# Decoder layer with per-sequence experts: the second feed-forward bias is loaded by SyncE and added by GpSimd instead of being multiplied in on TensorE

**Profiler page.** One profiled execution on the slowest core, in us unless ns is written; L12 is line 12 of the kernel. 1 busy time (PEld: TensorE's weight loads), 2 busy tenths in 40 slices (PEclk: granted clock), 3 DMA queues, 4 the chain that ended last, 5 costly groups with the idle time before them and its releaser, 6 DMA issues.

```text
span 305.5 us, 12028 instructions
## 1 busy us (share of the span) xinstructions
PE 276.8 (91%) x4744; PEld 232.4 (76%) x4744; DVE 233.3 (76%) x663; ACT 197.9 (65%) x425; POOL 105.4 (35%) x170
## 2 busy tenths in 40 slices
PE   8995897999999998999899999999999798989893
PEld 8974786797878787977797789768886677867671
DVE  0648486888788979897979797979797987475873
ACT  2775574576657666766667665757674947698654
POOL 4005221533343325232532344243424233112535
PEclk9999999999999999999999999999999999999999
DMA  6960038000100010001000100010000001521311
GB/s 216 176 159 2 2 111 231 22 2 19 46 1 0 17 43 2 0 17 43 0 0 17 43 0 0 17 43 0 0 17 17 2 2 41 205 107 45 136 48 53
DMA packets 18441, 14.53 MB, mean 48 GB/s; under 512 B 5640, under 2 KB 15920, under 8 KB 18416
## 3 DMA queue, kind: packets, MB, share of 16 engines
q1 hardware_dynamic: 17008, 13.25, 15.0%
q10 hardware_dynamic: 1280, 0.75, 1.1%
q0 software_dynamic: 128, 0.20, 0.2%
HBM read 8.94 MB, written 1.57 MB: 34 GB/s over the span
## 4 chain that ended last, share of the span: by engine, by line
PE 62%; issue 11%; DVE 10%; DMA 6%; ACT 4%; POOL 4%; SPq 1%; DVEq 0%; ACTq 0%; POOLq 0%
PE TR L1248 9%; PE AV L1018 7%; PE AV L1019 5%; PE AV L1020 5%; PE G L1092 4%; PE G L1026 4%; PE AV L1221 3%; PE SC L1071 3%; PE TR L1283 3%; PE TR L1026 3%; DMA rel_scratch<-rel 3%; DMA wsel<-w 2%; PE SC L1295 2%; PE G L1103 2%; DVE mx L695 2%
## 5 line engine op out<-in xcount | busy, mean ns | idle before, releaser
L574 POOL TENSOR_TENSOR p<-s,rc 128x512 f32<-128x512 f32 x32 | 33.4, 1045 | 41.6 <-DVE rc L677 41.6
L321 ACT ACTIVATE Y<-AV 128x512 f32<-128x512 f32 x48 | 28.6, 598 | 20.3 <-PE AV L1020 19.1
L1248 PE MATMUL TR<-wo,at 128*64 128x128 f32 x512 | 31.8, 276 | 2.9 <-issue 2.2
L598 POOL TENSOR_TENSOR rs<-ve,half 128x1 f32<-128x1 f32 x16 | 8.8, 552 | 68.0 <-DVE ve L841 68.0
L1248 PEld LDWEIGHTS TR<-wo,at 128*64 128x64 f32 x512 | 27.8, 137 | 5.7 <-issue 3.5
L565 POOL TENSOR_TENSOR kbd<-ktb,headmask 128x256 f32<-128x256 f32 x32 | 19.0, 616 | 32.7 <-DVE s L700 32.7
L1018 PE MATMUL AV<-xhi,whi 128*128 128x256 f32 x96 | 29.9, 312 | 0.1
L401 ACT ACTIVATE pt<-TR 128x512 f32<-128x512 f32 x32 | 17.5, 595 | 17.8 <-PE TR L1026 17.8
L1019 PE MATMUL AV<-xlo,whi 128*128 128x256 f32 x96 | 26.8, 280 | 0.0
L1020 PE MATMUL AV<-xhi,wlo 128*128 128x256 f32 x96 | 26.8, 279 | 0.0
L326 ACT ACTIVATE V<-AV 128x512 f32<-128x512 f32 x23 | 13.7, 597 | 13.5 <-PE AV L1020 12.8
(11 more groups left out here) (195 smaller groups left out, 752.4 us busy)
## 6 DMA issues: line engine op xcount, KB each, us to landing
wsel<-w SPq DMA_DIRECT2D x14, 257.0 KB, 2.5
xt_in<-in_xT SPq DMA_DIRECT2D x7, 192.0 KB, 2.4
ctxt<-in_ctxT SPq DMA_DIRECT2D x8, 128.0 KB, 2.3
xk<-in_x SPq DMA_DIRECT2D x8, 128.0 KB, 2.2
w<-in_W SPq DMA_DIRECT2D x1, 1024.0 KB
wsel<-in_W2T SPq DMA_DIRECT2D x1, 1024.0 KB
out_x<-x SPq DMA_DIRECT2D x16, 64.0 KB, 1.5
w<-in_Wq SPq DMA_DIRECT2D x2, 256.0 KB, 4.1
```

The costliest lines, as they stand in the source:

```text
L321: A(Y[:, :, u, :], y_bank(u).rearrange("p (a t) -> p a t", a=2), ACT.Copy).then_inc(s["y_sb"], 1)
L574: pl.tensor_tensor(p1[:, js, :, :].rearrange("p j b k -> p (j b) k"), s1[:, js, :, :].rearrange("p j b k -> p (j b) k"), rc1[:, js, :].rea ...
L1248: last = mm(TR[b * S:(b + 1) * S, 0, 0:D], at[:, j // 4, j % 4, b, :], wo[:, 4 * (j // 4 ^ b) + j % 4, :], start=(j == 0), stop=(j == J - 1))
```

**Old kernel.**

| | before |
|---|---|
| device time, median of 3 | 310.62 us |
| the profiled execution, its own time | 307.29 us |
| its span | 305.5 us |
| granted TensorE clock | 0.998 |
| PE busy | 276.8 us (91%) |
| DVE busy | 233.3 us (76%) |
| ACT busy | 197.9 us (65%) |
| POOL busy | 105.4 us (35%) |

**Computes.**

```python
last = hidden_states[:, -1, :]
logits = gelu(last @ Wp1 + bp1) @ Wp2 + bp2
sel = argmax(softmax(logits))                      # one expert for each of the 32 sequences
h = gelu(einsum('bsh,bhf->bsf', hidden_states, W1[sel]) + b1[sel][:, None, :])
reasoned = einsum('bsf,bfh->bsh', h, W2[sel]) + b2[sel][:, None, :]
out = reasoned @ Wo + bo
x = layernorm(hidden_states + 0.3 * out)
```

**Change tried.** TensorE's product of a one-hot column with `b2o`, which opened each `down(t)`, goes, with the one-hot columns. VectorE scales the eight bias rows by 0.3 and SyncE writes them to DRAM once. Then, for each of the 32 sequences, SyncE reads the expert's address and issues a DMA of that row, spread over the sequence's 64 partitions, to `b2x` (in a buffer of the attention). GpSimd adds `b2x` to `x2`, and `residual3` waits for that. The core of the diff:

```diff
...
-        b2o = sb("b2o", [E, D])
-        iota = sb("iota", [B, E])
+        b2o, b2s = sb("b2o", [E, D]), sb("b2s", [E, D])
...
-        ixw, ixr, ohw = sb("ixw", [B, B]), sb("ixr", [B, B]), sb("ohw", [B, B])
-        oht = [sb("oht%d" % g, [B, B]) for g in range(3)]
+        ixw, ixr = sb("ixw", [B, B]), sb("ixr", [B, B])
+        b2x = Y[:, 0, :, :].rearrange("p j t -> p (j t)").rearrange("p (t d) -> p t d", t=NT)
...
+        b2_scratch = nc.dram_tensor("b2_scratch", (E, WEXP), F32).ap()
...
+            def bias2(t):
+
+                sp.wait_ge(s["b2_st"], 16)
+                sp.wait_ge(s["sel_ok"], 1 if t < NT - 3 else 2 if t == NT - 3 else 3)
+                for b in range(2):
+                    e = sp.value_load(sel[0:1, 2 * t + b:2 * t + b + 1], min_val=0, max_val=(E - 1) * WEXP)
+                    sp.dma_start(b2x[b * S:(b + 1) * S, t, :],
+                                 b2_scratch.rearrange("e w -> (e w)")[bass.ds(e, D)].partition_broadcast(S)
+                                 ).then_inc(b2_ld[t], 16)
...
+            sp.wait_ge(s["b2s_ok"], 1)
+            sp.dma_start(b2_scratch[:, 0:D], b2s[:, :]).then_inc(s["b2_st"], 16)
             sp.wait_ge(s["sel_ok"], 1)
             sp.wait_ge(s["w2_sb"], 4)
             for t in range(WS + 1):
                 choose1(t)
+                if t >= 4:
+                    bias2(t - 4)
             for t in range(NT):
                 if t + WS + 1 < NT - 2:
                     choose1(t + WS + 1)
+                if t + 5 < NT - 3:
+                    bias2(t + 5)
+                if t == 6:
+                    for u in range(NT - 3, NT):
+                        bias2(u)
                 store(t)
...
+            def bias3(t):
+                pool.wait_ge(b2_ld[t], 32)
+                pool.wait_ge(s["x2_keep"], t + 1)
+                cols = slice(t * D, (t + 1) * D)
+                pl.tensor_tensor(x2[:, cols], x2[:, cols], b2x[:, t, :], ALU.add).then_inc(s["b2_add"], 1)
+
+            for t in range(4):
+                bias3(t)
             ln3(0)
             ln3(1)
             scale2(NT - 1)
             ln3(2)
             keep2(NT - 1)
+            for t in range(4, 8):
+                bias3(t)
             ln3(3)
             ln3(4)
             pool.wait_ge(s["route_set"], 3)
             pool.wait_ge(s["lg_sub"], 1)
             pl.tensor_tensor(pe_[:, :], ebase[:, :], lg[:, :], ALU.pow).then_inc(s["pexp_ok"], 1)
             for t in range(5, NT):
+                if t + 3 < NT:
+                    bias3(t + 3)
                 ln3(t)
...
-            def route_onehot(g):
-                n = GROUPS[g][1]
-                v.tensor_scalar(ohw[0:n, 0:E], iota[0:n, :], ixw[0:n, 0:1], None, ALU.is_equal
-                                ).then_inc(s["ohw_ok"], 1)
-                dve.wait_ge(s["ohw_ok"], g + 1)
-                v.transpose(oht[g][:, :], ohw[:, :]).then_inc(s["oh_ok"], 1)
-
             def b2_out():
                 dve.wait_ge(s["b2_ps"], 1)
                 v.tensor_tensor(b2o[:, :], AV[0:E, 0, 0:D], fbo[:, :], ALU.add).then_inc(s["b2_sb"], 1)
+                dve.wait_ge(s["b2_sb"], 1)
+                v.tensor_scalar(b2s[:, :], b2o[:, :], 0.3, None, ALU.mult).then_inc(s["b2s_ok"], 1)
...
             def residual3(t):
                 dve.wait_ge(s["f_ps"], t + 1)
-                dve.wait_ge(s["x2_keep"], t + 1)
+                dve.wait_ge(s["b2_add"], t + 1)
...
-                g = 0 if t < NT - 3 else 1 if t == NT - 3 else 2
-                pe.wait_ge(s["b2_sb"], 1)
-                pe.wait_ge(s["oh_ok"], g + 1)
-                i = 2 * t - GROUPS[g][0]
-                for b in range(2):
-                    mm(down_bank(t)[b * S:(b + 1) * S, :], oht[g][0:E, i + b:i + b + 1].broadcast_to([E, S]), b2o[:, :],
-                       start=True, stop=False)
                 for f in range(FC):
                     pe.wait_ge(s["h_sb"], 2 * FC * t + 2 * f + 2)
                     for b in range(2):
                         last = mm(down_bank(t)[b * S:(b + 1) * S, :], ht[:, t % HB, b, f, :],
                                   wsel[:, t % WS, b, O_W2 + f * D:O_W2 + (f + 1) * D],
-                                  start=False, stop=(f == FC - 1))
+                                  start=(f == 0), stop=(f == FC - 1))
...
```

More of the change, by code:

```diff
@@ L210, in build @@
             z2_ok st2_ok mv2_ok ve2_ok rs2_ok x2_ok x2_keep x2t_ps x2t_sb
-            w2_ps w2_sb b2_ps b2_sb ohw_ok oh_ok nb3_ok out2_ok route_set lg_sub hid_ps hid_sb lg_ps lg_sb lm_ok pexp_ok ls_ok lr_ok prob_ok pm_ok ix_ok ixw0_ok ixw_ok ixr_ok sel_ok
+            w2_ps w2_sb b2_ps b2_sb b2s_ok b2_st b2_add nb3_ok out2_ok route_set lg_sub hid_ps hid_sb lg_ps lg_sb lm_ok pexp_ok ls_ok lr_ok prob_ok pm_ok ix_ok ixw0_ok ixw_ok ixr_ok sel_ok
             wsel0_ok wsel1_ok h_ps h_sb f_ps y3_ok st3_ok mv3_ok ve3_ok rs3_ok out_ok out_st""".split()
@@ L214, in build @@
         wsel1_ld = [sem("wsel1_ld%d" % i) for i in range(WS)]
+        b2_ld = [sem("b2_ld%d" % t) for t in range(NT)]
         block = ctx.enter_context(nc.Block())
@@ L266, in _ @@
             sp.dma_start(fbo[:, :], din["fbo"].partition_broadcast(E)).then_inc(s["c_ffn"], 16)
-            sp.dma_start(iota[:, :], din["iota"]).then_inc(s["c_ffn"], 16)
             sp.dma_start(b2t[:, :], din["b2T"]).then_inc(s["c_ffn"], 16)
@@ L494, in _ @@
                 step(2 * q + 1, True, q=q)
-            act.wait_ge(s["c_ffn"], 176)
+            act.wait_ge(s["c_ffn"], 160)
             step(NT - 2, False, fill=False)
@@ L778, in route_index @@
                 dve.wait_ge(s["ix_ok"], g + 1)
-                dve.wait_ge(s["ixw0_ok"], 2)
+                dve.wait_ge(s["ixw0_ok"], 1)
                 v.tensor_copy(ixw[0:n, 0:1], ix8[0:n, 0:1]).then_inc(s["ixw_ok"], 1)
@@ L855, in step @@
                     route_index(0)
-                    route_onehot(0)
                 dve.wait_ge(s["q_ps"], t + 1)
@@ L884, in _ @@
             v.memset(ixw[:, :], 0.0).then_inc(s["ixw0_ok"], 1)
-            v.memset(ohw[:, :], 0.0).then_inc(s["ixw0_ok"], 1)
             v.memset(lg[:, :], 0.0).then_inc(s["route_set"], 1)
@@ L928, in _ @@
                 step(2 * q + 1, True, q=q)
-            dve.wait_ge(s["c_ffn"], 176)
+            dve.wait_ge(s["c_ffn"], 160)
             step(NT - 2, False, fill=False, q=NP - 1)
@@ L991, in _ @@
             route_index(1)
-            route_onehot(1)
             tile(4)
@@ L1005, in _ @@
             copy1(NT - 1)
-            route_onehot(2)
             for t in range(8, NT):
@@ L1326, in _ @@
                 step(2 * q + 1, True, q=q)
-            pe.wait_ge(s["c_ffn"], 176)
+            pe.wait_ge(s["c_ffn"], 160)
             step(NT - 2, False, fill=False, q=NP - 1)
@@ L1438 @@
         "onehot": bucket_rows(),
-        "iota": np.tile(np.arange(E, dtype=np.float32), (B, 1)),
         "ident": np.eye(P, dtype=np.float32),
```

**Forecast.** The feed-forward's tail, a chain alternating between TensorE and a wsel load and ending in GpSimd's powers, was taken as the bound; SyncE's queue delays the last power 17.7 us: 310.6 + 17.7 = 328.3 us, predicted 328 us, 318 to 336 us.

**Effect.** New time over old: 1.085, so slower.

| | before | after |
|---|---|---|
| device time, median of 4 | 310.25 us (307.05 to 310.71) | 336.75 us (334.40 to 339.43) |
| ratio to before | | 1.085 (1.074 to 1.097) |
| profiled execution, its own time | 307.29 us | 335.75 us |
| its span | 305.5 us | 333.9 us |
| tail: first wsel load issued | 257.08 us | 259.99 us |

The change costs 26.5 us by the medians (the ratio is of the fast runs; the 339.43 us of one run after is a slow one, and without it the median is 335.75 us). In the two profiled executions it is 28.4 us of span, of which 2.9 us had passed before the tail began and 25.5 us came in the tail.

The account below looks back on a forecast made before the run.

Parts of the forecast that it names:

- SyncE's serial queue decides, and the time goes up: SyncE's queue in the tail: 32 address reads and DMA issues strain it; slower by over 0.3%, chance 0.94.
- A bias load costs 1.1 us of the queue, and the last is issued by 310.7 us: SyncE's queue: 32 bias loads take 35.2 us; the second load of tile 12's bias is issued by 310.7 us.
- the sum of the queue's entries: SyncE's queue: first issue to 257.6 us, then 13 wsel loads (15.5 us), 32 bias loads (35.2), seven stores (2.4).
- The seven stores: SyncE's queue, ahead of tile 12's second bias load: seven stores at 0.34 us each, 2.4 us.
- The tail starts at 257.1 us: SyncE's queue: the wsel loads start at 257.1 us, from which the queue's entries are counted.
- It lands 2.35 us after its issue began, and GpSimd then needs 7.2 us to the last power: Tile 12's bias lands at about 312.6 us; GpSimd's remaining additions and powers ahead of tile 15's take about 7.2 us.
- 17.7 us forecast for the last power: GpSimd's power of tile 15 starts at 319.8 us in place of 302.10, 17.7 us later.
- TensorE's saving disappears: Down products on TensorE: the 0.36 us saved on each by removing four small matmuls is lost in the waits.
- the strongest way to the other side: Every bias arrives before its residual; eight final tiles save 0.36 us each, giving 307.7 us; faster by over 0.3%, chance 0.04.

**Why the mechanism was right and the size too small.**

The measured outcome, 26.5 us slower (310.25 to 336.75 us), has one main cause: the 32 address reads and DMA issues put into SyncE's queue take 38.4 us there, and that queue also feeds the weight copies, the bias rows and the stores of the tail. With this queue work alone, put into the kernel before without any other part of the change in use, the kernel took 333.6 us, and its tail (from the first weight load to the end) grew by 20.6 us; the whole change grew it by 25.5 us, from 48.4 to 73.9 us. With the additions and the removed product but no loads in the tail the kernel took 309.5 us against 310.5 us.

- *SyncE's serial queue decides, and the time goes up.* Right. The bias of tile 12, last in the queue behind tiles 13 to 15, was the one GpSimd waited for at the end, 9.95 us.
- *A bias load costs 1.1 us of the queue, and the last is issued by 310.7 us.* This is the step that failed: the sum of the queue's entries, from the first weight load to the last bias load, came to 53.6 us, and the queue took 62.0 us, 8.4 us more. So the forecast of 328 us, 318 to 336 us, fell short of the measured 336.75 us. Of the 8.4 us, 3.2 us are the load itself, 1.20 us and not 1.1 us, 32 times. The seven stores took 0.58 us and not 0.34 us each, 1.7 us. About 3.5 us are spread over the semaphore checks ahead of each pair and slower first reads (a gap and a read of 0.45 and 0.53 us ahead of the first load, 0.37 and 0.42 us in another place), and are not split further. In the span the last load was issued at 322.0 us, 11.3 us later than forecast; the remaining 2.9 us are the next point.
- *The tail starts at 257.1 us.* It started at 260.0 us in the profiled execution after. Between 50 and 58 us the granted clock of TensorE was 0.79 there and 1.00 in the profiled execution before, after an idle gap of 2.82 us at 47.63 us (2.21 us before), and matmuls ran at the lower level of 1.2 GHz until about 55 us (0.63 us for one that took 0.40 us before). The rows of the two profiled executions for that stretch (start:end, length, busy us and count of PE, PEld, DVE, ACT and POOL, granted clock, DMA share, GB/s), before:

```profile
50.00:58.00 8.00, 7.59 (x98) 5.58 (x95) 5.67 (x20) 3.30 (x8) 4.03 (x5) 1.00 0.33 98
```

  and after:

```profile
50.00:58.00 8.00, 7.50 (x72) 5.94 (x79) 3.59 (x13) 2.32 (x6) 2.01 (x3) 0.79 0.32 91
```

  It isn't the change: the changed kernel with its loads from a fixed address was granted 1.00 over the same stretch, and the kernel before with only SyncE's part added 0.71. The kernel without loads in the tail showed 0.77 over 45 to 60 us in its profiled execution, and its ten runs have the median of the kernel before within the noise. The stretch accounts for about half of the 2.9 us: the two executions were 0.84 us apart ahead of it and 2.35 us behind it. The row of before that gave the start came from an execution of 307.29 us, faster than the median of 310.25 us, so against the medians this point should count for less.
- *It lands 2.35 us after its issue began, and GpSimd then needs 7.2 us to the last power.* Right in size: 2.4 us and 6.6 us (323.99 to 330.54 us). The terms close: 17.7 us forecast for the last power, plus 8.4 (queue), less 0.6 (GpSimd), is the 25.5 us by which the tail grew; with 2.9 (start) it is 28.4 us, which is what the last power moved (302.10 to 330.54 us).
- *TensorE's saving disappears.* Right, but even without the waits it would have won nothing that the times show: the strongest way to the other side, 307.7 us if the biases came in time, was tested by leaving the loads out of the tail, and gave 309.5 us, ratio 0.999, with a tail 0.6 us shorter. GpSimd's additions of 0.45 us stand between its powers, and its stream ends the kernel.
- *Idle time in the queue* was not in the forecast as such. SyncE waited 24.1 us in the tail before; the 32 reads alone, 23 us, for which nobody waits, left the time at 309.2 us. But work that is waited for costs before the idle time is used up: 32 loads without reads (about 18.9 us of queue) took 316.6 us, with a tail 8.7 us longer than before, and 16 with reads (19.2 us) took 317.6 us, with a tail 8.5 us longer. In the first of them 7.9 us of SyncE's waits lay behind the last bias load, where they couldn't help it, and only 1.6 us ahead of it. 32 loads with reads took 336.75 us.
- *The order* of the loads, tile 12 behind tiles 13 to 15, is a small part: with tile 12 ahead the kernel took 334.0 us, and its tail was about 4 us shorter.

The Trainium skill, in "DMA: Bandwidth & Descriptors", section "Latency and other measured facts", gives about 600 ns as the floor of a `tensor_load`. Here the instruction itself took 0.27 us (median of 32) and the whole read with its arithmetic and gaps about 0.72 us; the measurement decides. The same page, in "Anatomy of one DMA — SWDGE (gpsimd) path", puts about 2 us of a DMA's time as fixed, mostly for the confirmed write, and says that a wait on a semaphore happens on the issuing sequencer before the dispatch. The first is stated for another path, but the traces agree in size: a bias load of 32 KB landed 2.4 us after its issue began. The second agrees with the kernel before: SyncE waited 6.3 us ahead of its first store, at 278.57 us, and the weight load behind that store was issued only at 279.64 us.

**What to carry to other kernels.**

Count the instructions of a queue that only issues DMAs as if they were an engine's: number of entries times the spacing seen in its timeline, held against its waits in the same stretch. Count only the waits that lie ahead of the entry that somebody needs: 23 us of reads that nobody waited for were free here, about 19 us of loads that were waited for cost 8.5 to 8.7 us. What doesn't fit is paid, and everything behind it (weights, stores) comes late too. Before work is taken from the busiest engine, look at which engine's stream ends the kernel: work moved onto that one, even 0.45 us a tile, can take back all that was saved.

**What the runs showed of the hardware that was not expected.**

- A DMA with an address read at run time took 1.20 us of SyncE's queue, one with a fixed address 0.59 us (median of the issue); the read's part is about 0.72 us (1.19 - 0.47); the issue itself was the shorter one where a read stood ahead of it, 0.47 against 0.59 us.
- The issue of the same 64 KB store took 0.33 us at the median before and 0.50 us after, 0.58 us in the rows where a bias load was issued just ahead of it. Why was not tried.
- A stretch of TensorE at the lower clock between 50 and 55 us came and went between executions of kernels with the same code there: granted clock 0.79 over 50 to 58 us in the changed kernel, 1.00 with its loads from a fixed address. Between the two profiled executions before and after it made about 1.5 us (2.35 less 0.84 us).
